# Source rows in 16 bits by a broadcast transfer, and more tiles by product, in a graph network's edge stages

### Which function is being tuned?

```python
for l in range(num_layers):                      # 3
    m = jnp.concatenate([x[src], edge_attr], axis=-1) @ msg_W[l] + msg_b[l]
    m = jax.nn.relu(m)
    aggr = jax.ops.segment_sum(m, dst, num_segments=n) * inv_cnt
    h = jnp.concatenate([aggr, x], axis=-1) @ agg_W[l] + agg_b[l]
    x = _l2norm(jax.nn.relu(h))
    if l < num_layers - 1:
        e = jnp.concatenate([x[src], x[dst], edge_attr], axis=-1) @ edge_W[l] + edge_b[l]
        edge_attr = jax.nn.relu(e)
```

### What does the change do?

The setup stage makes a copy of the source numbers in 16-bit floats, less half the number of nodes so that they are exact, in the order of the tiles' columns, and stores it in DRAM, one row of 512 a tile. In an edge stage SyncE loads the row of the next product tile to all 128 partitions with one transfer (`src_row`), once the compares of the one before are done, and the compares read it instead of `ps_src`; the spreading matmuls and their copies by ScalarE go. The rings are 5 tiles long in A (7 before) and 7 in B and C (8 before), which sets the share of tiles by product. The counts of A go five blocks a tile, over 125 tiles. The pipeline's unrolled start and end follow the rings, with a second loop in A after the counts.

```diff
-        R = 7 if counts else 8 if mixed else 6
+        R = 5 if counts else 7 if mixed else 6
...
+            src_row = sb("e_src_row", [P, CH], F16)
+            row_in, rows_asked = sem("e_row_in"), sem("e_rows_asked")
+            last_compare = lambda i: (BUSY if mixed else R) * i
...
+                def load_source_row(t, q, i):
+                    if q == R - 3 and not absent(t, q):
+                        if later(t, R):
+                            sp.wait_ge(hot_ok, last_compare(i))
+                            sp.sem_inc(rows_asked, 1)
+                        row = G.src_rows[bass.ds(t + 2, 1), :]
+                        sp.dma_start(src_row[:, :], bass.AP(row.tensor, row.offset, [[0, P], list(row.ap[-1])])).then_inc(row_in, 16)
...
                     if q == 0:
-                        dve.wait_ge(src_ready, i + 1)
+                        dve.wait_ge(row_in, 16 * (i + 1))
...
-                        ins = dve.tensor_scalar(hot[b][:, :, :].rearrange("p j e -> p (j e)"), ps_src[:, :], G.node_number[:, b:b + 1], None, ALU.is_equal)
+                        ins = dve.tensor_scalar(hot[b][:, :, :].rearrange("p j e -> p (j e)"), src_row[:, :], G.node_number[:, b:b + 1], None, ALU.is_equal)
...
-                def spread_sources():
-                    for j in range(J):
-                        ins = pe.matmul(ps_src[:, j * P:(j + 1) * P], src_now[:, j:j + 1].broadcast_to([P, P]), G.ident[:, :], start=True, stop=True)
-                    ins.then_inc(src_ready, 1)
...
-            LAST, BUSY = TURNS - 1, 5
+            LAST, BUSY = TURNS - 1, min(TURNS - 2, 5)
...
+            PERC = -(-S.NB // R)
+            assert S.NB * R + 6 <= S.T
+            wide = three(lambda q: sb(f"e_wide{q}", [P, PERC, P], BF16))
...
+    lead = 1 + -(-max(lag for lag, _ in stages) // ring)
+    lead = max(lead, 2)
...
+    if stop:
+        rounds(lead, stop)
+        for t in range(ring * stop, ring * min(stop + lead, last)):
+            turn(t // ring, t % ring)
+        if stop + lead < last:
+            S.late = True
+            rounds(stop + lead, last)
+            S.late = False
+    else:
+        rounds(lead, last)
...
+                sp.wait_ge(halved, TB)
+                for b in range(TB):
+                    rows = min(P, S.T - b * P)
+                    sp.dma_start(G.src_rows[b * P:b * P + rows, :],
+                                 rows_h[0:rows, b, :, :].rearrange("t j p -> t (j p)")).then_inc(rows_out, 16)
...
+                for b in range(TB):
+                    dve.tensor_scalar(rows_h[:, b, :, :], rows_f[:, 0, b, :].rearrange("t (p j) -> t j p", j=J),
+                                      -float(S.half), None, ALU.add).then_inc(halved, 1)
```

More of the change, by code:

```diff
@@ L36, in __init__ @@
         self.NW = -(-n // W)
+        self.late = False
+        self.half = self.NP // 2
+        assert self.half <= 2048
         assert self.T == self.TF + 1 and self.TR > 0 and self.T <= 512 and W >= H
@@ L42, in later, with pipeline @@
     return not (isinstance(t, int) and t < ring)
-def pipeline(eng, n, stages, ring=4, windows=None, stop=None):
+def pipeline(eng, n, stages, ring=4, windows=None, stop=None, S=None):
+    lead = 1 + -(-max(lag for lag, _ in stages) // ring)
+    lead = max(lead, 2)
     def turn(i, q0):
@@ L64, in turn, with rounds @@
                 step(ring * i + (q0 - lag), q, i + borrow)
-    last = stop or (n - 1) // ring
-    for t in range(2 * ring):
-        turn(t // ring, t % ring)
-    with eng.Fori(2, last) as i:
-        for q0 in range(ring):
-            turn(i, q0)
+    def rounds(first, last):
+        with eng.Fori(first, last) as i:
+            for q0 in range(ring):
+                turn(i, q0)
+    last = (n - 1) // ring
+    for t in range(lead * ring):
+        turn(t // ring, t % ring)
+    if stop:
[8 more added lines that the diff above has]
+        rounds(lead, last)
     for t in range(ring * last, n + max(lag for lag, _ in stages)):
@@ L162, in setup_phase @@
         src_f, dst_f = G.src_f[:, 0:S.T, :], sb("dst_f", [P, S.T, J], F32)
+        rows_h = sb("rows_h", [P, TB, J, P], F16)
         blk_i, tmp = sb("blk_i", [P, S.T, J], I32), sb("tmp", [P, S.T, J], F32)
@@ L167, in setup_phase @@
             sem(n) for n in ("idx_clear", "idx_in", "x_in", "x_clear", "rows_ready", "w_clear", "w_in"))
+        halved, rows_out = sem("halved"), sem("rows_out")
         ident_z, ident_ok, iotas, turned, moved, vch, cols_ok, topped, base_ok, spread = (
@@ L185, in _ @@
                 sp.dma_start(G.base_i[0:1, S.TF:S.T], dst[S.TF * CH:S.TF * CH + 1].rearrange("(t e) -> t e", t=1)).then_inc(idx_in, 16)
-                sp.wait_ge(x_clear, 2)
+                sp.wait_ge(x_clear, 1)
                 sp.dma_start(G.x[:, 0:S.NF, :], x[0:S.NF * P, :].rearrange("(b p) c -> p b c", p=P)).then_inc(x_in, 16)
                 sp.dma_start(G.x[0:S.NR, S.NF, :], x[S.NF * P:S.N, :]).then_inc(x_in, 16)
+                sp.wait_ge(halved, TB)
[3 more added lines that the diff above has]
+                                 rows_h[0:rows, b, :, :].rearrange("t j p -> t (j p)")).then_inc(rows_out, 16)
                 sp.wait_ge(x_in, 32)
+                sp.wait_ge(rows_out, 16 * TB)
             @block.gpsimd
@@ L198, in _ @@
                 pool.iota(G.iota_key[:, :], [[1, S.NB * W]], base=0, channel_multiplier=0, allow_small_or_imprecise_dtypes=True).then_inc(iotas, 1)
-                pool.iota(G.node_number[:, :], [[P, S.NB]], base=0, channel_multiplier=1, allow_small_or_imprecise_dtypes=True).then_inc(iotas, 1)
+                pool.iota(G.node_number[:, :], [[P, S.NB]], base=-S.half, channel_multiplier=1, allow_small_or_imprecise_dtypes=True).then_inc(iotas, 1)
                 pool.wait_ge(ident_z, 3)
@@ L222, in _ @@
                 dve.memset(G.x[:, :, :], 0.0).then_inc(x_clear, 1)
-                dve.memset(G.src_f[:, S.T:, :], 0.0).then_inc(x_clear, 1)
                 dve.memset(G.weights[:, :], 0.0).then_inc(w_clear, 1)
@@ L1280, in edge_phase @@
             hot = [sb(f"e_hot{b}", [P, J, P], BF16) for b in range(S.NB)]
-            ps_src, ps_g = pb("ps_src"), [pb(f"ps_g{k}") for k in (0, 1)]
-            src_now = sb("e_src_now", [P, J], F32)
-            src_taken, src_ready, hot_ok, picked, collected = (sem("e_" + n) for n in ("src_taken", "src_ready", "hot_ok", "picked", "collected"))
+            ps_g = [pb(f"ps_g{k}") for k in (0, 1)]
+            hot_ok, picked, collected = (sem("e_" + n) for n in ("hot_ok", "picked", "collected"))
         by_product = lambda q: (parts is not None and q == R - 1) or (mixed is not None and q == TURNS - 1)
@@ L1291, in edge_phase @@
             hot = [sb(f"e_hot{b}", [P, J, P], BF16) for b in range(2 * PER)]
-            ps_src, ps_g = pb("ps_src"), [pb(f"ps_g{k}") for k in (0, 1)]
-            src_now = sb("e_src_now", [P, J], F32)
+            ps_g = [pb(f"ps_g{k}") for k in (0, 1)]
             picked_x, picked_xT = idle[:, 0:C].rearrange("p (j c) -> p j c", j=J), idle[:, C:2 * C]
-            src_taken, src_ready, hot_ok, picked, collected, x_turned, x_evac = (
-                sem("e_" + n) for n in ("src_taken", "src_ready", "hot_ok", "picked", "collected", "x_turned", "x_evac"))
+            hot_ok, picked, collected, x_turned, x_evac = (
+                sem("e_" + n) for n in ("hot_ok", "picked", "collected", "x_turned", "x_evac"))
             place = {}
@@ L1302, in edge_phase @@
             COLLECT, TURN = BUSY, BUSY + 1
+        products = parts is not None or mixed is not None
+        if products:
+            src_row = sb("e_src_row", [P, CH], F16)
+            row_in, rows_asked = sem("e_row_in"), sem("e_rows_asked")
+            last_compare = lambda i: (BUSY if mixed else R) * i
+            assert S.T % R != 0
         if counts:
             adj, turned_dram = counts
[L1305 to L1308, removed]
+            PERC = -(-S.NB // R)
+            assert S.NB * R + 6 <= S.T
+            wide = three(lambda q: sb(f"e_wide{q}", [P, PERC, P], BF16))
+            turned_u8 = ring(lambda q: sb(f"e_turned{q}", [P, PERC * P], mybir.dt.uint8))
+            ps_c = ctx.enter_context(nc.psum_tensor("ps_c" + tag, [P, -(-PERC // 4) * 512], F32))
             widened, counts_turned, counts_ok, storing, widening = (sem("e_" + n) for n in ("widened", "c_turned", "c_ok", "storing", "widening"))
             counts_out = ring(lambda q: sem(f"e_c_out{q}_"))
-            group = lambda q: (4 * q, min(4 * q + 4, S.NB))
-            unturned = lambda t: not (isinstance(t, int) and t >= S.NB * R)
+            group = lambda q: (PERC * q, min(PERC * q + PERC, S.NB))
+            unturned = lambda t: not (S.late or isinstance(t, int) and t >= S.NB * R)
         if reload:
             CHUNKS = (S.T - 1) // R
-            assert S.NB * S.NP % CHUNKS == 0
+            CHUNK = -(-S.NB * S.NP // CHUNKS)
             reloaded = sem("e_reloaded")
@@ L1372, in load_counts @@
                     if q == 0 and not (isinstance(i, int) and i >= CHUNKS):
```

(23 more changed lines are left out.)

### What did one profiled run look like?

The page is one execution under the profiler, slowest core; times in us unless marked ns, Lnnn a source line. Parts: engine busy times, 40 slices in busy tenths (PEclk is TensorE's granted clock), DMA queues, the critical chain, the costliest instruction groups (busy, mean ns, idle before and its releaser), DMA issues. The chain is left out here.

```text
span 4547.6 us, 118014 instructions
## 1 busy us (share of the span) xinstructions
PE 3718.7 (82%) x33436; PEld 3266.1 (72%) x33436; DVE 3371.4 (74%) x10023; ACT 1731.6 (38%) x5964; POOL 2808.4 (62%) x2947
## 2 busy tenths in 40 slices
PE   2888888888595777777768889898879888888877
PEld 1677767777594666666657888888858888888777
DVE  5788888888756777767737778777657777777565
ACT  0555555555213444444322333333323333333220
POOL 0777777777003777777717777777717777777500
PEclk9999999999697999999959999999959999999879
DMA  1111111111002333333324444444322322222100
GB/s 29 37 35 35 35 35 35 35 35 30 8 2 58 98 99 100 99 95 99 101 54 128 125 124 133 123 129 127 114 73 86 88 85 85 86 85 86 51 1 9
DMA packets 397961, 328.77 MB, mean 72 GB/s; under 512 B 189467, under 2 KB 347474, under 8 KB 397796
## 3 DMA queue, kind: packets, MB, share of 16 engines
q1 hardware_dynamic: 301322, 182.28, 13.9%
q0 software_dynamic: 93440, 143.92, 12.7%
q10 hardware_dynamic: 3034, 0.56, 0.1%
HBM read 251.73 MB, written 74.75 MB: 72 GB/s over the span
## 5 line engine op out<-in xcount | busy, mean ns | idle before, releaser
L575 POOL DMA_INDIRECT s_rows<-table,s_index x808 | 773.5, 957 | 246.9 <-issue 217.0
L1076 PE MATMUL ps_p<-parts,adj 128*128 128x192 bf16 (+1 forms) x3750 | 334.2, 249 | 67.1 <-DVE parts L1154 64.4
L1076 PEld LDWEIGHTS ps_p<-parts,adj 128*128 128x128 fp8e4 x3750 | 321.1, 118 | 80.1 <-issue 41.0
L696 ACT ACTIVATE s_away<-iota_p,src_neg 128x128 f16<-128x128 f16 x808 | 255.3, 386 | 0.0
L758 PE MATMUL ps_counts<-s_ohkey,s_ohsrc 128*128 128x500 f16 x808 | 214.2, 389 | 40.6 <-issue 40.1
L604 DVE TENSOR_SCALAR s_ohkey<-iota_key,s_key 128x500 f16<-128x500 f16 x808 | 243.3, 362 | 0.0
L740 PE MATMUL ps_turned<-iota_key,iota_p 128*128 128x256 f16 x1212 | 178.3, 287 | 37.4 <-PEq L134 37.4
L625 DVE TENSOR_TENSOR adj<-adj,ps_counts 128x500 f32 x202 | 134.0, 664 | 53.0 <-issue 52.1
L740 PEld LDWEIGHTS ps_turned<-iota_key,iota_p 128*128 128x128 f16 x1212 | 124.6, 103 | 54.5 <-issue 37.6
L716 ACT ACTIVATE s_mdiag<-stack_id,s_mcol 80x20 f32<-80x20 f32 x202 | 62.6, 310 | 212.6 <-DVE s_mcol L631 211.1
L1399 POOL DMA_INDIRECT e_rows0B<-src_table,e_index0B x104 | 99.8, 960 | 70.5 <-ACT e_index3B L1522 39.1
(11 more groups left out here) (1017 smaller groups left out, 13800.1 us busy)
## 6 DMA issues: line engine op xcount, KB each, us to landing
s_rows<-table,s_index POOLq DMA_INDIRECT x808
adj<-turned_counts SPq DMA_DIRECT2D x25, 400.0 KB
s_ea<-in_edge_attr_dram SPq DMA_DIRECT2D x201, 32.0 KB
e_ea0A<-in_edge_attr_dram SPq DMA_DIRECT2D x29, 128.0 KB
e_ea1A<-in_edge_attr_dram SPq DMA_DIRECT2D x29, 128.0 KB
e_ea2A<-in_edge_attr_dram SPq DMA_DIRECT2D x29, 128.0 KB
e_ea3A<-in_edge_attr_dram SPq DMA_DIRECT2D x29, 128.0 KB
e_ea4A<-in_edge_attr_dram SPq DMA_DIRECT2D x29, 128.0 KB
```

Of the source, the lines that this page charges most:

```text
L575: pool.indirect_dma_start(rows[q][:, j, :], None, table0, bass.IndirectOffsetOnAxis(ap=index[q][:, j:j + 1], axis=0)).then_inc(rows_in[q], 16)
L696: ins = act.activation(away[q][:, j, :], G.iota_p[:, :], ACT.Abs, bias=G.src_neg[:, bass.ds(t, 1), j])
L1076: ins = pe.matmul(ps[n % NPS][:, 0:n_cols], weights[:, b, m * P:(m + 1) * P], parts[(k - 1) % 2][:, b, 0:n_cols], start=(b == 0), stop=(b ...
```

### How long did it take before?

| | before |
|---|---|
| median of three runs | 4562.31 us (4559.87 to 4562.45) |
| profiled execution | 4549.42 us, span 4547.6 us |
| PE busy over the span | 3718.7 us, 82% |
| DVE busy | 3371.4 us, 74% |
| ACT busy | 1731.6 us, 38% |
| POOL busy | 2808.4 us, 62% |
| gathers of stage A | 1420 to 2300 us |
| gathers of stage B | 2390 to 3290 us |
| gathers of stage C | 3383 to 4283 us |

### What was predicted before the run?

GpSimd's gather issues were taken to bound the edge stages. From 4562 us, 91 us of saved gathers come off, 28 us lost to TensorE and 2 us of setup are added: 4501 us, predicted as 4500, range 4455 to 4545.

### Faster or slower?

Slower: a run takes 8.9% more time than it did.

The change made the kernel slower: 4971.41 us (median of four, 4952.85 to 4980.49) against 4562.38 us, ratio 1.089 (95% interval 1.0857 to 1.0923), 409 us more. The prediction was 4500 us.

A forecast was written before the change was run, and what follows sets the result against it.

The forecast's parts named there:

- Gathers bound the stages, and 91 us of them go.: Edge stages: GpSimd's gather issues set the pace; fewer gathers save 61 us in the first, 15 us in each other.
- 819 plus 20: First edge stage: 819 us expected after the saved gathers, plus 20 us of gain allowed as lost to TensorE.
- 885 plus 4: Second and third edge stages: 885 us each expected after the saved gathers, plus 4 us allowed as lost to TensorE.
- TensorE has room: 758 us of work in 819 us, so 20 us of gain are lost.: First edge stage: twelve more product tiles leave TensorE 0.3 us idle a tile, nearly the limit, costing 20 us of gain.
- Fast compares leave gathers alone, as in the attention stage.: Edge stages: gathers beside fast 16-bit compares should keep the 0.96 us they kept in the attention stage.
- The compare's price: Edge stages: a VectorE compare on 16-bit numbers in SBUF takes 0.36 us, against 0.74 us from 32-bit PSUM.
- The wait for the row hides.: Edge stages: VectorE's wait for each row's transfer is hidden behind products still queued, so no time was added.
- The path to "slower" that the prediction named: Edge stages: VectorE stalls at each of 96 rows, TensorE starves behind it, giving 4600 us; slower had chance 0.09.
- The rounding and the store of the rows cost 2 us.: Setup stage: rounding the source numbers to 16 bits and storing the rows adds an estimated 2 us.

### Why was the prediction wrong?

The main cause is in the first edge stage: in its turns with counts TensorE became the limit, as a serial chain in which it idled twice and then, in most turns, ran its products at 1.2 GHz. With the products put ahead of the count transposes and nothing else changed, the kernel fell from 4971 to 4729.65 us, the stage from 1138 to 908 us, and the granted clock in its counting part rose from 0.75 to 0.93. The second cause is in the other two edge stages: VectorE's fast 16-bit compares stretched GpSimd's gathers. With the compares reading a 32-bit copy in PSUM the two stages fell from 959 and 981 us to 912 and 902 us, compared with a run in which the row was asked for equally early, and a gather's mean was back at 0.97 us. With both undone together the kernel took 4579.24 us, which is no gain over the 4553.49 us of the kernel before on the same chip.

Point by point:

- *Gathers bound the stages, and 91 us of them go.* The bound was right before the change. Sixteen gathers did set the 20.2 us of the rounds of the first stage without counts. But the condition, that nothing else becomes the limit, held in no stage as a whole. Even with both causes undone the first stage took 910 us, where the forecast had 819 plus 20, and the others 898, where it had 885 plus 4.
- *TensorE has room: 758 us of work in 819 us, so 20 us of gain are lost.* This was the step that cost most. The first stage took 1138 us, 319 us above the 819 us of its gathers. The amount of work wasn't the error: with the products first, TensorE was busy for 729 us. A sum of busy time can't see order. In each turn TensorE transposes features, waits for ScalarE (0.56 us), does messages and scatter, waits for ScalarE's cast of the last counts (0.86 us), transposes counts and only then starts its 20 product matmuls. Before, a round of seven turns took 30.2 us at the pace of its gathers, 4.3 us a turn, and the chain fitted. After, the gathers left a turn 20.2 / 5 = 4.04 us, and with five count blocks instead of four and a fifth instead of a seventh of the products the chain took 5.03 us at 2.4 GHz. In rounds of 34.2 us at a granted clock of 0.75, two product matmuls took 0.32 instead of 0.165 us. The 14 us over a gather-bound round can be split as an estimate: four turns of 5.03 us and the round's first of 5.96 us make 26.1 us at the high clock, so roughly 6 us are the chain and 8 the clock (50 pairs of product matmuls at 0.155 us more are 7.8 us). No run has the one without the other. How much of the chain is the fifth count block and how much the larger share by product is open too.
- *The clock was left out of the forecast.* It was 0.95 to 0.96 in all stages before, and matmul lengths were taken at that level. The Trainium skill, "TensorE: Matmul & The Clock Gate", in "HAM oscillation — how this bites in real kernels", describes a loop in which a wait in each step, for a DMA and 3 to 5 us long, lets the clock fall so that the next step starts at the low rate. This trace agrees in the pattern and has much shorter waits: idle times of 0.56 and 0.86 us a turn went with 0.75, and with the second gone the clock was 0.93. The same two waits stood in early turns that ran at 2.4 GHz, so what tipped the clock isn't shown.
- *Fast compares leave gathers alone, as in the attention stage.* The compare's price was right, 0.35 us, but the conclusion wasn't. In the second and third stages a gather's mean went from 0.966 to 1.108 and 1.095 us, and 696 of them took 88 and 78 us more than 708 had. The reading of the attention stage was right for that stage: beside runs of mostly four such compares 5 of its 808 gathers took more than 1.5 us. It didn't carry over, since in the second stage 110 of 696 did. When a run of compares starts within a gather doesn't decide it. In the attention stage, and in the first edge stage too, runs began at every point of a gather, from its first to its last tenth of a microsecond, and left it under 1.2 us. What decides stays open. The Trainium skill, "SBUF — State Buffer", section "SBUF: two separate sides", says that VectorE's two-port forms and GpSimd lock a shared pair of ports against each other for a whole instruction, and that GpSimd can't write the descriptors of its DMAs meanwhile. The trace agrees in the second stage, where each of the 110 long gathers overlapped a run of compares and the 2.12 us one ended 0.11 us after the last of five; in the first stage of the changed kernel the same compares made only 9 of 648 gathers long.
- *The wait for the row hides.* It didn't, but where it was taken out it was a small term. It cost VectorE 141, 131 and 11 us in the three stages. Asking two tiles earlier in the second and third removed it from the second and shortened that stage by 28 us and the kernel by 19, about the spread of the changed kernel's own runs. The path to "slower" that the prediction named was this one, and it wasn't the main one: the third stage waited for a row only once, 10.6 us, and was as slow. In the first stage it was never taken out. With the products first, a turn in which VectorE had waited 4.98 us for the row took TensorE 7.2 us instead of 4.2, so the row may have a part in the 71 us that this stage still stood above its forecast with both causes undone. No run shows how much.
- *The rounding and the store of the rows cost 2 us.* No run shows this term by itself. The first gather came at 1420.1 us before, at 1427.0 us in the changed kernel, and at 1420.1 to 1421.6 us in the four kernels with the same setup.

### What carries over to other kernels?

Where an engine's busy time comes close to a loop's pace, write out its turn in order, with each wait, and compare that chain with the pace, which moves when a ring gets shorter; work that depends on nothing belongs where the engine waits. A faster form of an instruction may be dearer when a neighbour is the bottleneck: here about 255 us less of VectorE's work a stage cost 47 and 79 us, since GpSimd's gathers are the pace. Check a "no harm" read in one stage against how both engines' instructions fall in the other.

### What did the runs show of the hardware?

- A gather issue of GpSimd that normally takes 0.94 us took 1.6 to 2.6 us in 110 of the second stage's 696 cases, each time beside a run of five 16-bit compares from SBUF (0.26 us apart); against compares from PSUM in 32 bits (0.66 us apart) the largest in the second stage was 1.37 us. The same compares left most gathers of the first stage and of the attention stage alone. Single compares took up to 0.57 us instead of 0.34.
- TensorE can run a long stretch, 650 us, 76% busy at a mean granted clock of 0.75, and the same work, in another order, 81% busy at 0.93. The slower stage also varied more: its gathers spanned 1137, 1141 and 1162 us in three kernels that share its code.
